# Counting duplicate edges inside the scatter-add steps of a graph residual norm on one core

**Trace summary.** One profiled execution on the slowest core, in us unless ns is written; L12 is line 12 of the kernel. 1 busy time (PEld: TensorE's weight loads), 2 busy tenths in 40 slices (PEclk: granted clock), 3 DMA queues, 4 the chain that ended last, 5 costly groups with the idle time before them and its releaser, 6 DMA issues.

```text
span 1384.6 us, 25861 instructions
## 1 busy us (share of the span) xinstructions
PE 1290.5 (93%) x7662; PEld 1127.8 (81%) x7662; DVE 1199.5 (87%) x2685; ACT 944.7 (68%) x1627; POOL 547.6 (40%) x504
## 2 busy tenths in 40 slices
PE   7999999999999999999999999997999798999990
PEld 6878878888888888888888887886888687788880
DVE  6999999999989999999998997987778587778882
ACT  6877677787777787787786786776566455556551
POOL 0000000000001555555555555555332777767764
PEclk9999999999999999999999999999899999999995
DMA  9766866777753777787786786774543243434321
GB/s 309 243 231 244 283 229 245 251 274 273 249 192 135 200 218 205 215 245 197 209 247 190 210 244 173 218 205 114 169 118 102 94 129 112 131 116 141 120 77 48
DMA packets 97768, 263.24 MB, mean 190 GB/s; under 512 B 17454, under 2 KB 31656, under 8 KB 85332
## 3 DMA queue, kind: packets, MB, share of 16 engines
q1 hardware_dynamic: 66888, 213.68, 44.5%
q0 software_dynamic: 30816, 48.78, 16.2%
HBM read 122.83 MB, written 142.03 MB: 191 GB/s over the span
## 4 chain that ended last, share of the span: by engine, by line
issue 25%; POOL 21%; DMA 20%; PE 19%; DVE 12%; POOLq 1%; DVEq 0%; ACT 0%; SPq 0%; ACTq 0%
DMA aggr_table<-sums,add_at 14%; PE z L886 11%; POOL xg L501 7%; PE z L927 5%; POOL aggr L528 5%; POOL out_dram L550 5%; DVE before L686 3%; PE xT L854 2%; DVE h_lo L662 2%; DVE x_lo L654 2%; DVE y L821 2%; DMA xin<-in_x_dram 2%; DMA out_dram<-y 2%; POOL aggr_table L514 2%; POOL add_at L482 1%
## 5 line engine op out<-in xcount | busy, mean ns | idle before, releaser
L580 ACT ACTIVATE h<-z,bias 128x512 f32<-128x512 f32 (+1 forms) x492 | 338.3, 688 | 167.3 <-PE z L886 159.2
L582 ACT ACTIVATE h_hi<-z,bias 128x512 fp32r<-128x512 f32 (+1 forms) x492 | 338.3, 688 | 0.0
L662 DVE TENSOR_TENSOR h_lo<-h,h_hi 128x1024 fp32r<-128x1024 f32 (+1 forms) x246 | 297.8, 1211 | 4.1 <-ACT h_hi L582 4.0
L654 DVE TENSOR_TENSOR x_lo<-xT,x_hi 128x1024 fp32r<-128x1024 f32 (+1 forms) x122 | 148.1, 1214 | 89.2 <-ACT x_hi L572 89.2
L927 PE MATMUL z<-hi_w,h_hi 128*128 128x256 f32 (+1 forms) x980 | 199.8, 285 | 2.2 <-DVE y L821 2.2
L482 POOL COPY add_at<-own_i 128x4 int32 (+2 forms) x25 | 20.1, 805 | 458.4 <-DMA aggr_table<-zeros 392.3
L514 POOL DMA_INDIRECT aggr_table<-sums,add_at x98 | 167.7, 1711 | 77.0 <-ACT sums L618 46.6
L927 PE MATMUL z<-lo_w,h_hi 128*128 128x256 f32 (+1 forms) x980 | 197.5, 283 | 0.0
L927 PE MATMUL z<-hi_w,h_lo 128*128 128x256 f32 (+1 forms) x980 | 197.1, 282 | 0.0
L826 DVE BATCH_NORM_STATS2 stats<-y 128x6 f32<-128x256 f32 (+1 forms) x490 | 172.3, 414 | 5.9
L927 PEld LDWEIGHTS z<-hi_w,h_hi 128*128 128x128 f32 (+1 forms) x980 | 159.8, 190 | 12.7 <-issue 2.6
(11 more groups left out here) (80 smaller groups left out, 2191.5 us busy)
## 6 DMA issues: line engine op xcount, KB each, us to landing
aggr_table<-zeros SPq DMA_DIRECT2D x40, 1280.0 KB, 9.5
out_dram<-y SPq DMA_DIRECT2D x48, 1024.0 KB, 4.3
xin<-in_x_dram SPq DMA_DIRECT2D x47, 1024.0 KB, 6.5
dst_add<-in_dst_dram SPq DMA_DIRECT2D x48, 256.0 KB, 5.4
e_in<-in_edge_attr_dram SPq DMA_DIRECT2D x24, 512.0 KB, 6.4
x_edge<-xg SPq DMA_DIRECT2D x24, 512.0 KB, 3.0
xin<-x_edge SPq DMA_DIRECT2D x24, 512.0 KB, 4.9
dst_row<-in_dst_dram SPq DMA_DIRECT2D x24, 256.0 KB, 9.5
```

The source lines that it names most:

```text
L580: nc.scalar.activation(kept[:, m, 0:N], z[:, m, 0:N], ACT.Relu, bias=bias[:, m:m + 1]).then_inc(relu_done, 1)
L582: nc.scalar.activation(hi[:, step.slot(2), m, 0:N], z[:, m, 0:N], ACT.Relu, bias=bias[:, m:m + 1]).then_inc(high_done, 1)
L654: nc.vector.tensor_tensor(lo[:, :, 0:N], xT[:, :, 0:N], hi[:, :, 0:N].bitcast(FP32), ALU.subtract).then_inc(x_split, 1)
L662: nc.vector.tensor_tensor(lo[:, step.slot(2), :, 0:N], kept[:, :, 0:N], hi[:, step.slot(2), :, 0:N].bitcast(FP32), ALU.subtract).then_inc( ...
```

**Starting point.**

| what | value |
|---|---|
| time, median of 3 runs | 1384.9 us (1382.99 to 1390.91) |
| profiled execution: its own time / span of its trace | 1386.42 us / 1384.6 us |
| busy over the span | PE 93%, DVE 87%, ACT 68%, POOL 40% |
| busy of 140 us in pair steps (560 to 700 us) | PE 139.6, DVE 130.3, ACT 106.7, POOL 80.6 |
| ScalarE's `sums` copy waiting for adds to land, 445 to 940 us | 102.4 us in 40 of the pair steps |
| a mark of `before` (L686) of 128x256 / 128x128 / its accumulator read | 681 / 441 / 86 ns |
| an equality of `same` (L765) of 128x256 / 128x128 | 448 / 307 ns |
| chain of waits, 445 to 940 us | landing of the adds 40.3%, "issue" 30.2%, gathers of x on POOL 19.1%, copy to `add_at` 4.0% |

**Computes.**

```python
aggr = jax.ops.segment_sum(edge_attr, dst, num_segments=50000)   # scatter-add, 12500 edges
collected = jnp.concatenate([x, aggr], axis=-1)
h = jax.nn.relu(collected @ W1 + b1)      # 512 -> 256
h = jax.nn.relu(h @ W2 + b2)              # 256 -> 256
out = layernorm(x + h @ W3 + b3)          # over the 256 columns
```

**Patch.** The marking of steps 0 to 24 and its loads of `dst_row` go. In a pair step the two equalities become equality times a mask (ones, and ones on and above the diagonal), with the count as accumulated output; the sums then run over edges up to and with the edge itself. Two small VectorE instructions turn the counts of the pair into its two columns of `own_i`. GpSimd now copies the list of rows to add to (`add_at`) in every pair step, two columns each, where before it copied four in every second one. ScalarE normalizes three of a step's four row blocks in all steps below 98, where before it was three in steps 0 to 21 and two after. Targets minus spare rows are worked out once at the start.

```diff
     def act_norms(step):
-        return 3 if step.c + 3 <= GROUPS else 2
+        return 3 if step.c < FIRST_EDGE else 2
@@ sync
-                g = s + 2
-                if g.c <= GROUPS:
-                    reached(sp, own_known, g.count(plus=-3))
-                    load_dst_row(dst_row[:, g.slot(RING), :], ...)
@@ gpsimd
                     reached(pool, added, pair.count(32))
+                    reached(pool, own_known, pair.count(plus=1))
+                    list_rows(add_at, add_at_set, own_i, group * SUB + j0, pair.slot(2), P, 2,
+                              pair.count(plus=1))
                     if j0 == 0:
-                        list_rows(add_at, add_at_set, own_i, group, half, P, J)
                         reached(pool, x_kept[half], pair.turns(4, 16))
-                        list_rows(x_from, x_from_set, dst_i, group, half, P, J)
+                        list_rows(x_from, x_from_set, dst_i, group * SUB, half, P, J, group + 1)
...
                             out_offset=bass.IndirectOffsetOnAxis(
-                                ap=add_at[0:P, half, j0 + j:j0 + j + 1], axis=0),
+                                ap=add_at[0:P, pair.slot(2), j:j + 1], axis=0),
@@ vector
-            def mark_count(group, P, J):
-                ...
+            def own_count(pair, gc, group, P, j0, J):
+                for j in range(2):
+                    nc.vector.scalar_tensor_tensor(
+                        out=same[0:P, pair.slot(2), j:2 * j + 1, 0:P],
+                        in0=dst_rows_of(dst_add[:, gc % 2, :], slice(j0, j0 + j + 1), P, J),
+                        scalar=dst_f[0:P, bass.ds(group * SUB + j0 + j, 1)],
+                        in1=upto[0:P, 1 - j:2, 0:P], op0=ALU.is_equal, op1=ALU.mult,
+                        accum_out=n_upto[0:P, pair.slot(2), j:j + 1]).then_inc(same_done, 1)
+            def own_shift_of(pair, group, P, j0):
+                reached(dve, same_done, pair.count(2, 2))
                 nc.vector.scalar_tensor_tensor(
+                    out=own_shift[0:P, :], in0=n_upto[0:P, pair.slot(2), :], scalar=2.0,
+                    in1=to_spare_all[0:P, bass.ds(group * SUB + j0, 2)],
+                    op0=ALU.min, op1=ALU.mult).then_inc(own_shift_done, 1)
+            def own_row(pair, group, P, j0):
+                cols = bass.ds(group * SUB + j0, 2)
+                reached(dve, own_shift_done, pair.count(plus=1))
+                nc.vector.tensor_tensor(own_i[0:P, cols], own_shift[0:P, :], below[0:P, cols],
                                         ALU.add).then_inc(own_known, 1)
@@ vector, pair step
-                    for j in range(2):
-                        last = nc.vector.tensor_scalar(
-                            same[0:P, pair.slot(2), j:2 * j + 1, 0:P], ...
-                            dst_f[0:P, bass.ds(group * SUB + j0 + j, 1)], None, ALU.is_equal)
-                    last.then_inc(same_done, 1)
+                    own_count(pair, gc, group, P, j0, J)
...
-                if marked:
-                    mark_count(*marked)
+                if now:
+                    own_row(pair, group, P, j0)
@@ tensor
-                    reached(pe, same_done, pair.count(plus=1))
+                    reached(pe, same_done, pair.count(2, 2))
```

More of the change, by code:

```diff
@@ L123, in is_tail @@
         return step.c == PLAIN or step.c == PLAIN + 1
-    loops = [(2 * RING, min(GROUPS, CLEARS) - RING), (GROUPS + RING, min(CLEARS, ADD0 - 2)),
+    loops = [(2 * RING, min(CLEARS, ADD0 - 2)),
              (ADD0 + RING, ADD_END - RING), (ADD_END + RING, PLAIN - RING),
@@ L167, in bass_gnn_residual_norm @@
         identity = sb("identity", [LANES, LANES])
-        earlier = sb("earlier", [LANES, 2, LANES])
+        upto = sb("upto", [LANES, 2, LANES])
         spare = sb("spare", [LANES, SUB])
@@ L196, in bass_gnn_residual_norm @@
         out_i = sb("out_i", [LANES, CHUNKS], INT32)
-        dst_row = sb("dst_row", [LANES, RING, STEP], INT32)
         dst_add = sb("dst_add", [LANES, 2, STEP], INT32)
@@ L204, in bass_gnn_residual_norm @@
         sums = sb("sums", [LANES, 2, 2, D])
-        before = sb("before", [LANES, SUB, 2, LANES], BF16)
         above = sb("above", [LANES, 2, 2, LANES], BF16)
-        n_before = sb("n_before", [LANES, SUB])
+        n_upto = sb("n_upto", [LANES, 2, 2])
+        to_spare_all = sb("to_spare_all", [LANES, CHUNKS])
+        below = sb("below", [LANES, CHUNKS])
         n_above = sb("n_above", [LANES, SUB])
-        to_spare = sb("to_spare", [LANES, 2, SUB])
-        shift = sb("shift", [LANES, 2, SUB])
+        to_spare = sb("to_spare", [LANES, SUB])
+        shift = sb("shift", [LANES, SUB])
+        own_shift = sb("own_shift", [LANES, 2])
         xg = sb("xg", [LANES, 2, SUB, D])
         minus_mean = sb("minus_mean", [LANES, SUB])
-        add_at = sb("add_at", [LANES, 2, SUB], INT32)
+        add_at = sb("add_at", [LANES, 2, 2], INT32)
         x_from = sb("x_from", [LANES, 2, SUB], INT32)
@@ L251, in bass_gnn_residual_norm @@
         scattered = [sem(f"scattered{n}") for n in range(RING)]
-        dst_row_loaded = [sem(f"dst_row_loaded{n}") for n in range(RING)]
         dst_add_loaded = [sem(f"dst_add_loaded{n}") for n in range(2)]
         e_loaded = [sem(f"e_loaded{n}") for n in range(2)]
-        n_before_done, to_spare_done, shift_done, own_known = (
-            sem("n_before_done"), sem("to_spare_done"), sem("shift_done"), sem("own_known"))
+        own_shift_done, own_known = sem("own_shift_done"), sem("own_known")
         n_above_done, out_spare_done, out_shift_done, out_known = (
@@ L302, in pair_of @@
             return pair, group, LANES, 2 * pair.slot(2), SUB
[L304 to L308, removed]
         def dst_rows_of(rows, sub, n_lanes, n_sub):
@@ L366, in _ @@
                          ).then_inc(dst_loaded, 16)
-            for g in range(2):
-                load_dst_row(dst_row[:, g, :], dst_row_loaded[g], g, STEP)
             load_tile(Step(0, 2))
@@ L388, in slot @@
                     ).then_inc(x_kept[half], 16)
-                g = s + 2
-                if g.c <= GROUPS:
-                    reached(sp, own_known, g.count(plus=-3))
-                    load_dst_row(dst_row[:, g.slot(RING), :], dst_row_loaded[g.slot(RING)],
-                                 g.count(), edge_tail if g.c == GROUPS else STEP)
                 ahead = s + 2 - ADD0
@@ L408, in slot @@
                     if f.c == 0:
-                        sp.wait_ge(same_done, PAIRS)
+                        sp.wait_ge(same_done, 2 * PAIRS)
                     reached(sp, out_known, f.count(plus=-1))
@@ L459, in _ @@
             nc.gpsimd.memset(identity[:, :], 0.0).then_inc(masks_cleared, 1)
-            nc.gpsimd.memset(earlier[:, 0, :], 1.0).then_inc(masks_cleared, 1)
-            nc.gpsimd.memset(earlier[:, 1, :], 0.0).then_inc(masks_cleared, 1)
+            nc.gpsimd.memset(upto[:, 0, :], 1.0).then_inc(masks_cleared, 1)
+            nc.gpsimd.memset(upto[:, 1, :], 0.0).then_inc(masks_cleared, 1)
             pool.wait_ge(masks_cleared, 3)
@@ L466, in _ @@
                                     ).then_inc(constants, 1)
-            nc.gpsimd.affine_select(out=earlier[:, 1, :], in_=earlier[:, 1, :], compare_op=ALU.is_ge,
-                                    fill=1.0, base=0, pattern=[[1, LANES]], channel_multiplier=-1
+            nc.gpsimd.affine_select(out=upto[:, 1, :], in_=upto[:, 1, :], compare_op=ALU.is_ge,
+                                    fill=1.0, base=-1, pattern=[[1, LANES]], channel_multiplier=-1
                                     ).then_inc(constants, 1)
@@ L476, in apart, with list_rows @@
                 pool.sem_inc(pool_passed, 1)
-            def list_rows(to, semaphore, of, group, half, P, J):
+            def list_rows(to, semaphore, of, first, half, P, J, done):
                 apart()
                 nc.gpsimd.tensor_copy(to[0:P, half, 0:J],
-                                      of[0:P, bass.ds(group * SUB, J)]).then_inc(semaphore, 1)
-                reached(pool, semaphore, group + 1)
+                                      of[0:P, bass.ds(first, J)]).then_inc(semaphore, 1)
+                reached(pool, semaphore, done)
                 apart()
@@ L525, in slot @@
                     reached(pool, aggr_transposed, f.count(plus=-1))
-                    list_rows(aggr_from, aggr_from_set, dst_i, f.count(), f.slot(2), P, J)
+                    list_rows(aggr_from, aggr_from_set, dst_i, f.count(SUB), f.slot(2), P, J,
+                              f.count(plus=1))
                     for j in range(J):
@@ L540, in slot @@
                     reached(pool, out_known, f.count(plus=1))
-                    list_rows(out_at, out_at_set, out_i, f.count(), f.slot(2), P, J)
+                    list_rows(out_at, out_at_set, out_i, f.count(SUB), f.slot(2), P, J,
+                              f.count(plus=1))
                     if J > act_norms(step):
@@ L664, in low_of_h @@
                                         ).then_inc(split_done, 1)
```

(56 more changed lines are left out.)

**Forecast.** The prediction took VectorE to bound steps 0 to 24 and GpSimd's loop the pair steps: 1384.9 - 19 (marking gone) + 28 (list copies) = 1394 us, range 1370 to 1412 us.

**Effect.** New time over old: 1.0101, so slower.

| | before | after |
|---|---|---|
| time, median | 1384.9 us (1382.99 to 1390.91, 5 runs) | 1399.75 us (1396.22 to 1401.82, 5 runs) |
| ratio to before | | 1.0101, 95% interval 1.0072 to 1.0131 |
| span of the profiled execution | 1384.6 us | 1400.0 us |
| up to start 2 of `x_lo` | 21.5 us | 22.5 us |
| starts 2 to 25 (marking before) | 233.5 us | 212.1 us |

The change made the kernel 1% slower. The lower five lines of the table are worked out from the starts of `x_lo`, one a step, in the one profiled execution of each kernel: its starts number 2, 25, 45 and 94 are at 21.48, 255.02, 439.09 and 946.37 us before, and at 22.54, 234.63, 421.43 and 963.07 us after. The differences are +1.1, -21.4, +2.7, +34.3 and -1.3 us, together +15.4 us, the difference of the spans.

The account below looks back on a forecast made before the run.

Parts of the forecast that it names:

- 19 us saved early: Steps 0 to 24: without marking, the VectorE-bound stretch falls to TensorE's pace of plain steps, 24 x 0.81 = 19 us saved.
- 28 us lost in the pair steps: Pair steps: GpSimd's added list copies cost 34 us, less about 6 us of lag, 28 us added.
- GpSimd's loop sets the pair steps: Pair steps, 10.27 us each: GpSimd's landing, gather and adds set the pace, or within a tenth, though TensorE looks full.
- One more list copy: Every second pair: GpSimd's loop gets a new copy, 1.00 us plus 0.40 us until seen, 24 x 1.4 = 34 us.
- 6 us of lag: Pair steps: about 6 us of the list-copy cost that TensorE can take up before its transposes are held.
- VectorE's and ScalarE's additional work in a pair step fits: Pair steps: masked counts, about 0.5 us more VectorE and two tiny instructions a step, less one normalization, fit under GpSimd's pace.
- The small instructions: Pair steps: VectorE's two tiny instructions a step are done well before GpSimd asks, as it lags the sums.
- The way to the other side: Pair steps: TensorE alone sets 10.27 us, the copy disappears in slack, 1366 us; chance of faster by over 0.5%: 0.27.

**Why the prediction was right, and where it was not.**

The forecast was 1394 us, by 19 us saved early and 28 us lost in the pair steps; the kernel took 1399.75 us, slower, within the range.

- **Removing the marking from the first 25 steps saves about 19 us, because VectorE bounds them and TensorE is next.** Right. The stretch took 21.4 us less, their chain of waits went from VectorE's instructions to TensorE's alone, and TensorE's busy share there from 226.6 to 239.4 of 240 us. Of this, 2.7 us went back in the plain steps, which in the kernel before began with four steps of 8.4 to 9.0 us right behind the marking and now run at 9.34 us throughout. The new constants cost 1.1 us at the start. By the first pair step the kernel was 17.7 us ahead.
- **GpSimd's loop sets the pair steps, and TensorE's fullness in the profile hides it.** Right, and this is the main cause of the measured outcome: the pair steps grew from 507.3 to 541.6 us, by more than the early saving. With only the per-pair list copies put into the kernel before, the pair steps grew by 42.4 us and the time from 1388.6 to 1433.7 us; with only these copies taken off GpSimd in the changed kernel, the pair steps fell by 23.0 us and the time to 1375.3 us.
- **One more list copy costs 1.00 us and 0.40 us until it is seen, 24 x 1.4 = 34 us, less 6 us of lag.** This term was mis-sized, and the sum came near by luck: half of the loss was not in it. The new copy takes 0.18 us; with its waits the copies add 0.59 us between landing and gather in odd pairs and 0.07 us in even ones, 16 us over all. The 1.00 us was no price of a copy: it was a copy held by VectorE, as 21 of the 24 in the kernel before were. The rest of the 34.3 us is adds and gathers that are issued more slowly, 18 us more busy time for the same instructions: a GpSimd instruction that starts while VectorE runs a long instruction on two SBUF tensors is longer by about what that one still has to run, and 47 adds and gathers were long in the changed kernel where it had been 31. The list copies alone bring such a shift about: put into the kernel before, they made 68 adds and gathers long. With VectorE's long instructions made shorter and reading one SBUF tensor each, the changed kernel's pair steps fell by 34.9 us and those of the kernel before by 11.6 us: of the 34.3 us between them 11.0 us stayed and 23.3 us went. That 11.0 us are less than 16 fits that the kernel before, with that edit, waits for TensorE in 32 of 49 pair steps; it was not tested. The 6 us of lag no run shows.
- **VectorE's and ScalarE's additional work in a pair step fits.** Right as far as it was tested. With the normalizations shared out as before the change, the pair steps took 538.4 instead of 541.6 us. The masked counts alone were not run; that the list copies cost the kernel before 42.4 us without them, and that VectorE's instructions have 5.3 of 541.6 us in the changed kernel's chain of waits, leaves them no large part.
- **The small instructions are done well before GpSimd asks.** "Well before" was not so, but it cost nothing: in 4 pair steps VectorE's rows (`own_i`) were the last thing that GpSimd's copy waited for, and in these they came at most 0.08 us behind the landing of the adds.
- **The way to the other side, GpSimd's copy vanishing in slack of the loop, at 1366 us.** It did not come. In the changed kernel's pair steps the chain of waits ran through GpSimd and its landings throughout, not through TensorE; TensorE's pace of 10.06 us lay 0.2 us under the loop's 10.27 us, so nothing of note could be hidden.

**What to carry to other kernels.**

When a loop of issue, landing and next issue on GpSimd sets a stage, count everything between a landing and the next issue, even an instruction of 0.2 us with its two semaphores. The duration of a GpSimd instruction in the profile is its price only if it was not held: look at the shortest of its kind, and at what VectorE was running when the long ones started. A change of phase in such a loop can cost as much as the work that was added, so a saving in one stage should be bought with work on an engine that no chain of waits runs through in the other.

**What the runs showed of the hardware.**

GpSimd's instructions were held when they started under a VectorE instruction on two SBUF tensors, and not when they had started first. A copy of 128x2 or 128x4 integers takes 0.18 us alone and 1.14 us when it starts under an `h_lo` of 1.22 us, and then ends with it (610.36 and 610.32 us); all 41 held `add_at` copies of the two kernels end so, within 0.05 us. The issue of an indirect add goes from 1.59 to 2.63 us and that of a gather from 1.01 to 1.56 us. The Trainium skill, page "SBUF — State Buffer", section "SBUF: two separate sides", states that VectorE and GpSimd share one pair of SBUF ports, and that a VectorE instruction in a two-port mode, or one with two SBUF inputs against a GpSimd instruction that reads SBUF, and the GpSimd instruction take it in turn: the one that starts first has it for its whole length, while the other blocks. The held copy, the 1.04 us added beside an `xb` of 1.23 us, and the 133 instructions that were not held under `x_lo` and `y` agree with it. The other direction does not show in these traces: in the kernel before, the 48 `h_lo` that started under a GpSimd instruction took 1.217 us in the mean and the 52 others 1.221 us. That the four replacements still hold adds, 2.01 us beside an `xb` of 0.81 us, would fit its two-port mode; which mode they ran in no trace here shows.

The loop is sensitive to phase in a way that does not add up from its parts: adding the list copies to the kernel before cost 42.4 us, 17 us of it in later landings whose cause stays open, and taking them out of the changed kernel gave 23.0 us.
